# Sorting edge records by matmuls: operands one group older, six instead of five columns per group

### What is the reference?

```
messages = h_fwd[src] * direction[:, 0:1] + h_rev[src] * direction[:, 1:2]
scores = leaky_relu(einsum('ef,hf->eh', messages, attn_forward[0]))
norm = exp_scores / (segment_sum(exp_scores, dst)[dst] + 1e-10)
outs = [segment_sum(messages * norm[:, hd:hd + 1], dst) for hd in range(H)]
```

### What was edited?

Six columns per group are sorted by matmuls, so 126 columns of the 392 are sorted so and 266 are scattered. In group n TensorE sorts with the operands that ScalarE weighed in group n - 2. Its sorting begins one group later and ends with two sorts behind the last group. Four products follow each of the 14 steps of a group, as before, until all 54 (before: 45) are issued.

```diff
-SORT = 5
+SORT = 6
 SORTED = SORT * (G - 8 + 1)
 SCATTERED = T - SORTED
 VALUES = 9
+PER_J = -(-SORT * VALUES // GT)
...
-            def turn(i, sorting=False):
+            def turn(i, sorted_from=SLOTS):
                 for u in range(SLOTS):
                     n = i * SLOTS + u
-
+                    sorting = u >= sorted_from
 
                     pe.wait_ge(values_ready, n + 1 + 2)
                     pe.sem_inc(pe_pass, 1)
                     if sorting:
-                        sort_operands(i * SLOTS + (u - 7))
+                        sort_operands(i * SLOTS + (u - 8))
...
                             if sorting:
-                                sort_some(u, 4 * j, 4 * j + 4)
+                                sort_some(u + 1, PER_J * j, PER_J * j + PER_J)
...
-            with pe.Fori(2, CELL_TURNS) as i:
-                turn(i, sorting=True)
-            sort_operands(G - 8 + 1)
-            sort_some(0, 0, SORT * VALUES)
+            turn(2, sorted_from=1)
+            with pe.Fori(3, CELL_TURNS) as i:
+                turn(i, sorted_from=0)
+            for m in range(G - 8, G - 8 + 2):
+                sort_operands(m)
+                sort_some(m + 1, 0, SORT * VALUES)
```

### What does the profiler show before the change?

One profiled execution on the slowest core, in us unless ns is written; L12 is line 12 of the kernel. 1 busy time (PEld: TensorE's weight loads), 2 busy tenths in 40 slices (PEclk: granted clock), 3 DMA queues, 4 the chain that ended last, 5 costly groups with the idle time before them and its releaser, 6 DMA issues. The chain is left out here.

```text
span 4060.5 us, 76166 instructions
## 1 busy us (share of the span) xinstructions
PE 2871.3 (71%) x28039; PEld 2437.5 (60%) x28039; DVE 3355.4 (83%) x5926; ACT 2714.2 (67%) x5607; POOL 1328.7 (33%) x1111
## 2 busy tenths in 40 slices
PE   1215454446981566664699996999969999769997
PEld 0113232324651343432699985999949999569997
DVE  4997777746643788877999998999979999799998
ACT  1226666652122554552799986999959999689997
POOL 1777888877776777760000000000000000000000
PEclk9997666668995666776899998999989999889999
DMA  8222222226831222231021210121111212102122
GB/s 303 33 28 29 38 29 36 19 9 163 200 92 48 54 54 53 54 43 40 8 80 49 64 54 25 49 82 50 52 41 49 67 53 64 45 14 77 49 64 65
DMA packets 328345, 246.45 MB, mean 61 GB/s; under 512 B 83504, under 2 KB 316210, under 8 KB 326962
## 3 DMA queue, kind: packets, MB, share of 16 engines
q1 hardware_dynamic: 244476, 188.23, 15.8%
q0 software_dynamic: 78944, 29.73, 7.6%
q10 hardware_dynamic: 4566, 23.91, 1.5%
HBM read 213.46 MB, written 28.32 MB: 60 GB/s over the span
## 5 line engine op out<-in xcount | busy, mean ns | idle before, releaser
L450 POOL DMA_INDIRECT table<-adj_value,adj_cell x392 | 622.7, 1588 | 226.3 <-issue 146.0
L750 DVE TENSOR_SCALAR_CACHE_REDUCE adj_same<-adj_rows,adj_key 128x1792 bf16<-128x1792 f32 (+1 forms) x392 | 457.8, 1209 | 145.1 <-PE adj_ps_c L523 81.7
L523 PE MATMUL adj_ps_c<-adj_pair,adj_same 128*128 128x2 bf16 x2940 | 130.5, 165 | 492.3 <-DVE adj_same L750 179.4
L1163 POOL DMA_INDIRECT l_row<-node_rows,l_rec x416 | 420.0, 1010 | 134.2 <-issue 126.5
L1708 PE MATMUL g3a_ps<-g_parts,g3a_pos 128*128 128x195 bf16 x2500 | 429.2, 248 | 40.0 <-DVE g3a_side L1814 38.8
L1708 PE MATMUL g0a_ps<-g_parts,g0a_pos 128*128 128x195 bf16 x2500 | 428.5, 248 | 37.9 <-DVE g0a_side L1814 36.4
L1708 PE MATMUL g1a_ps<-g_parts,g1a_pos 128*128 128x195 bf16 x2500 | 429.0, 248 | 34.6 <-DVE g1a_side L1814 33.2
L1708 PE MATMUL g2a_ps<-g_parts,g2a_pos 128*128 128x195 bf16 x2500 | 428.3, 248 | 35.4 <-DVE g2a_side L1814 33.9
L523 PEld LDWEIGHTS adj_ps_c<-adj_pair,adj_same 128*128 128x128 bf16 x2940 | 125.3, 103 | 545.9 <-issue 520.2
L1176 PE MATMUL l_ps<-l_value,l_hot 128*128 128x260 f32 x832 | 333.4, 560 | 156.4 <-DVE l_acc L1344 90.3
L1710 PE MATMUL g3a_ps<-g_parts,g3a_side 128*128 128x195 bf16 x2500 | 429.0, 248 | 0.0
(11 more groups left out here) (431 smaller groups left out, 7141.7 us busy)
## 6 DMA issues: line engine op xcount, KB each, us to landing
gcn_cols<-table SPq DMA_DIRECT2D x24, 1600.0 KB
g_cols<-table SPq DMA_DIRECT2D x32, 1024.0 KB, 5.4
adj_rows<-key_rows SPq DMA_DIRECT2D x28, 896.0 KB, 4.5
table<-zeros ACTq DMA_DIRECT2D x8, 2512.5 KB, 27.0
g_cols<-table SPq DMA_DIRECT2D x16, 1152.0 KB, 5.9
g_cols<-table SPq DMA_DIRECT2D x24, 768.0 KB, 4.7
g_er<-er_rows SPq DMA_DIRECT2D x64, 256.0 KB, 3.5
g_cols<-table SPq DMA_DIRECT2D x12, 864.0 KB, 5.1
```

What stands on the lines that cost most here:

```text
L450: pool.indirect_dma_start(out=table.rearrange("(w o) -> w o", o=1), out_offset=bass.IndirectOffsetOnAxis(cell[:, u, k:k + 1], 0), in_=valu ...
L523: last = pe.matmul(ps[u][:, 2 * k:2 * k + 2], same[:, r * GT + k, :], equal, start=(j == 0 and k == 0), stop=False, skip_group_check=True)
L750: dve.tensor_scalar(same[:, r * GT + j:(r + 1) * GT, :].rearrange("p k q -> p (k q)"), rows[:, u, j * P:GT * P], key[:, bass.ds(n * GT + j ...
L1163: pool.indirect_dma_start(out=row[:, u, k, :], out_offset=None, in_=node_rows, in_offset=bass.IndirectOffsetOnAxis(rec[:, j, 0:1].bitcast( ...
```

### How fast was the old version?

| what | value |
|---|---|
| median of 3 runs | 4063.41 us |
| profiled execution | 4062.65 us, span 4060.5 us |
| GpSimd busy | 1328.7 us (33%) |
| TensorE, VectorE, ScalarE busy | 2871.3, 3355.4, 2714.2 us |
| table additions (line 450) | 392 indirect DMAs, 1588 ns each |
| record scatters (line 139) | 287 indirect DMAs, 986 ns each |

### Faster or slower?

Change in run time: -0.7%.

The changed kernel takes 4034.81 us, the median of 4 runs (4031.48 to 4036.88), against 4062.71 us for the kernel before measured beside it (4 runs, 4061.39 to 4065.71). The ratio is 0.993, with a 95% interval from 0.9916 to 0.9944: some 28 us less.

The account below looks back on a forecast made before the run. GpSimd was taken to bound the table stage and the end of the convolutions. Saving 26.5 us there plus about 1 us at the table stage's end takes 4063.4 to about 4036 us, range 4031 to 4042.

Parts of the forecast that it names:

- the end of the table stage: Table stage's end: sorted records written before GpSimd is done instead of after, worth 0 to 3 us, about 1 in the sum.
- The price of a scatter: End of the convolutions: GpSimd scatters alone, one column every 1.26 us; twenty-one fewer end 26.5 us earlier, nearly all showing.
- The table stage stays at GpSimd's pace: Table stage: GpSimd, never idle over 0.3 us between DMAs, keeps 28.96 us per group; nothing gained in the middle.
- The ring of the other three engines: Table stage loop of TensorE, VectorE and ScalarE, one turn per group: from 29.02 us to 24 to 25 us.
- The weighing: ScalarE in the ring: nine more weighings per group at 0.29 us each add 2.6 us.
- The 2 to 3 us for nine more products: TensorE in the ring: the added matmuls per group cost some 2 to 3 us.
- Operands one group older give no time, they make room: Ring: TensorE no longer waits some 15 us a turn for ScalarE; counts and weighing overlap, keeping turns below GpSimd's 28.96 us.
- The node rows were thought to land just when GpSimd ends: End of the convolutions: GpSimd would end at about 1215 us, about when node rows sent at 1211.27 us land.
- The way to the slower side: Table stage: VectorE holds the ring at 31 us or more, 38 us lost against 26.5 gained, about 4075 us; slower 0.04.

### Why was the prediction right?

The time was forecast at 4036 us and came out at 4034.81 us. The main cause is that GpSimd issues 21 indirect DMAs fewer at the end of the convolutions, where it alone sets when the edge layer begins. Its last scatter there ends at 1216.17 us instead of 1241.74 us, and the edge layer begins 27.3 us earlier. With only 21 scatters taken from the kernel before (their records never reach the edge layer), the kernel took 4027.35 us against 4061.47 us; with 21 scatters put back into the changed kernel it took 4057.83 us against 4060.13 us, a ratio of 0.9995 (0.9986 to 1.0005). That the sum came out within 1.2 us is in part luck: the 1 us that it had for the end of the table stage did not come, and 1.7 us that it did not have came from a shorter way between GpSimd's last scatter and the edge layer.

- **The price of a scatter, 1.26 us, 26.5 us in all.** Right. From its first scatter of the convolutions to its last GpSimd took 288.62 us before and 262.16 us after, 26.5 us less. It is bound there by issuing: in the kernel before, where it scatters alone (1214 to 1241 us), each scatter still takes 0.96 us and 0.30 us to the next, with the 16 DMA engines 3% busy. The Trainium skill, page "Perfetto Trace Analysis", section "What 'DMA-bound' means", names this as one kind of being DMA-bound: the issuing engine's track is solid with DMAs, and that time is the making of descriptors and not the movement of data. The trace agrees as far as it goes, with DMAs on GpSimd for 0.96 of each 1.26 us and the 3% just given; what GpSimd does in the 0.96 us no run here shows.
- **The table stage stays at GpSimd's pace.** Right: 28.96 us per group before, 28.94 us after. (Before the change GpSimd's idle time between two DMAs there was 0.46 us at most, not 0.3 us as stated.) The ring of the other three engines, one turn per group of columns, was forecast to shorten from 29.0 us to 24 to 25 us a turn; it ran at 22.9 us until it was three groups ahead, and then waited for GpSimd. The weighing grew by 2.6 us a turn, from 13.24 to 15.88 us, as forecast. The 2 to 3 us for nine more products had no row beside them; the trace of the kernel before has 895 of them in 230.7 us of TensorE between 340 and 910 us, 2.3 us for nine.
- **Operands one group older give no time, they make room.** Mostly right. With six columns and the operands of the group just before, the ring needs 33.35 us a turn, GpSimd waits 80.4 us in 19 groups for its values, and the kernel took 4114.78 us, slower by 53 us: six columns without the older operands would have been a loss. With the older operands and still five columns it took 4055.4 us against 4061.47 us. Those 6 us were not expected. Its profile shows 3.8 us of them in the table stage, in shorter DMAs of GpSimd, which the kernels with older operands and six columns do not show, and 1.9 us in the convolutions, where one idle time of GpSimd was 2.1 us shorter; the cause stays open.
- **The end of the table stage, 0 to 3 us for writing the sorted records earlier.** Nothing. They are sent at 823.67 us instead of 900.95 us, but the next stage's first VectorE instruction follows GpSimd's last scatter by 5.62 us in both kernels (906.02 to 911.64, 906.91 to 912.53 us). The store had not been what ended the stage.
- **The node rows were thought to land just when GpSimd ends.** The step was off and cost nothing. With 21 more scatters taken from the changed kernel the edge layer began another 10.8 us earlier. There it follows the last node rows in 4.1 us; in the changed kernel it follows GpSimd's last scatter in 8.7 us, and that way had been left out of the comparison. After the change GpSimd still ends this stage.
- **The way to the slower side**, a ring held at 31 us or more by VectorE, did not come about with the older operands. While the ring turned in 22.9 us, from 316 to 591 us, ScalarE was the busiest of its three engines (262.0 of 275 us; VectorE 247.2, TensorE 192.6).

The two profiled executions differ by 31.1 us, more than the medians; 2.6 us of that are in the edge layer and 1.2 us behind it. The edge layer took 623.8 to 630.6 us in the profiles of the seven kernels, two of which leave out records, so a cause in the change is not shown.

### What carries over to other kernels?

When two engines run at nearly the same pace in a stage, moving work from one to the other can lose more than it gains until the receiving side has been given room (here 53 us lost without it, 28 us gained with it); look there for a wait that is only a matter of which buffer is used, as TensorE's 15 us wait for operands that could be one group older. What the moved work is worth is read where the relieved engine works alone: here a whole stage later, in 30 us at the end of the convolutions. And count the way from an engine's last instruction to the next stage, not only the instruction: it differs by engine and decides which one is next.

### What did the runs show of the hardware?

- From GpSimd's last indirect DMA to its next instruction, behind the barrier of the stage, 9.24 to 9.25 us pass in the three profiles in which it had worked some 30 us alone at the end of the convolutions (the kernel before, the older operands alone, the scatters put back) and 7.54 us in the three in which the node rows had been sent only some 4 us before it ended (the kernel after, the kernel before with 21 scatters fewer, six columns without the older operands). The trace does not show what the 1.7 us are.
- The edge layer follows the row of GpSimd's last scatter by 8.7 us in the kernel after, and the row of the last node rows by 4.1 us where these came last. The Trainium skill, page "Perfetto Trace Analysis", section "DMA Instruction — SWDGE (GPSIMD)", says that the profile ends the row of such a DMA of GpSimd when its descriptors are written, not when the data have moved. The 8.7 us do not contradict it, but how much of them is the data's way no run here separates.
- GpSimd's pace in the table stage moves by a few tenths of a microsecond per group between kernels in which it never waits for the ring (28.77 to 28.96 us), by the length of its own DMAs: most additions take 1.55 us, a few up to 2.7 us.
- In each of the seven profiles GpSimd stands idle once amid the scatters of the convolutions, always behind the 113th of them, for 5.7 to 7.9 us (7.81 us before, 6.76 us after). No row shows what it waits for; with up to 2 us between kernels it moves the end of the stage by more than a scatter does.
